# A decoder layer whose transposed scores take the negated maximum as one f16 number

**Trace summary.** The page is one execution under the profiler, slowest core; times in us unless marked ns, Lnnn a source line. Parts: engine busy times, 40 slices in busy tenths (PEclk is TensorE's granted clock), DMA queues, the critical chain, the costliest instruction groups (busy, mean ns, idle before and its releaser), DMA issues.

```text
span 903.8 us, 30306 instructions
## 1 busy us (share of the span) xinstructions
PE 830.6 (92%) x12379; PEld 673.9 (75%) x12379; DVE 658.9 (73%) x1361; ACT 512.3 (57%) x1084; POOL 275.5 (30%) x339
## 2 busy tenths in 40 slices
PE   5789999989999989999999999999996889999996
PEld 3567777777777767777777777867775568999995
DVE  5867677767777768787876778776874736488887
ACT  2346555656566546555665665556654533588773
POOL 5143224221612251225224421522250102233332
PEclk9999999999999999999999999999999879999999
DMA  7356544453555544554554545545457655666653
GB/s 216 110 154 165 165 122 150 123 171 114 154 144 150 155 134 129 155 149 148 153 161 134 156 146 160 160 125 156 133 171 253 221 190 168 190 201 208 180 172 93
DMA packets 90804, 143.30 MB, mean 159 GB/s; under 512 B 11346, under 2 KB 79506, under 8 KB 86832
## 3 DMA queue, kind: packets, MB, share of 16 engines
q1 hardware_dynamic: 86592, 132.59, 48.5%
q0 software_dynamic: 4080, 8.82, 3.8%
HBM read 101.60 MB, written 39.68 MB: 156 GB/s over the span
## 4 chain that ended last, share of the span: by engine, by line
PE 48%; DMA 23%; DVE 10%; ACT 7%; issue 6%; SPq 5%; DVEq 0%; POOLq 0%; POOL 0%; ACTq 0%
PE ps L1611 11%; DMA k_dram<-k_two 10%; DMA sums<-y_sb,g_token 9%; PE ps L1604 9%; PE ps L1685 6%; PE ps L1663 5%; PE ps L1627 4%; DMA k_st<-k_dram 4%; SPq L1075 3%; ACT k_two L1366 3%; PE ps L1921 3%; DVE negmax L506 2%; ACT pT L1393 2%; DVE k_two L500 2%; PE ps L1942 2%
## 5 line engine op out<-in xcount | busy, mean ns | idle before, releaser
L506 DVE TENSOR_REDUCE negmax<-ps 112x1 f32<-112x1500 f32 x121 | 207.4, 1714 | 43.6 <-PE ps L1627 42.8
L1393 ACT ACTIVATE pT<-ps 125x448 f32<-125x448 f32 x384 | 195.9, 547 | 25.6 <-PE ps L1663 21.7
L1224 POOL TENSOR_TENSOR ctx_lo<-ctx_raw,ctx_hi 128x250 fp32r<-128x250 f32 x188 | 130.5, 726 | 232.2 <-DVE ctx_hi L491 232.2
L1663 PE MATMUL ps<-qbd,k_st 98*128 98x112 f16 x1536 | 129.4, 216 | 14.9 <-ACT pT L1393 5.6
L1663 PEld LDWEIGHTS ps<-qbd,k_st 98*128 98x128 f16 x1536 | 87.3, 99 | 73.1 <-issue 23.9
L500 DVE SCALAR_TENSOR_TENSOR k_two<-ps,bk_sb,k_two 128x500 f16<-128x500 f32 x96 | 70.8, 737 | 88.4 <-ACT k_two L1366 88.4
L1366 ACT ACTIVATE k_two<-ps,bk_sb 128x500 f16<-128x500 f32 x96 | 65.0, 677 | 94.1 <-PE ps L1604 74.5
L1349 ACT COPY v_sb<-ps 125x512 f32<-125x512 f32 x96 | 56.4, 587 | 106.4 <-PE ps L1611 106.4
L1627 PE MATMUL ps<-k_st,qbd 96*112 96x500 f16 x363 | 98.0, 378 | 4.5 <-issue 4.5
L1685 PE MATMUL ps<-pT,v_sb 125*17 125x56 f32 x6144 | 92.1, 216 | 6.9 <-issue 6.9
L1685 PEld LDWEIGHTS ps<-pT,v_sb 125*17 125x17 f32 x6144 | 80.5, 99 | 23.1 <-issue 17.9
(11 more groups left out here) (260 smaller groups left out, 1507.7 us busy)
## 6 DMA issues: line engine op xcount, KB each, us to landing
k_st<-k_dram SPq DMA_DIRECT2D x288, 125.0 KB, 2.6
w_sb<-w SPq DMA_DIRECT2D x25, 1024.0 KB
ctx_raw<-ctx_T SPq DMA_DIRECT2D x48, 500.0 KB, 4.4
k_dram<-k_two SPq DMA_DIRECT2D x96, 250.0 KB, 3.8
xs<-zeros SPq DMA_DIRECT2D x28, 260.0 KB
w_sb<-w POOLq DMA_DIRECT2D x4, 1024.0 KB, 11.3
xg<-xs SPq DMA_DIRECT2D x21, 130.0 KB
a_x<-x_tok SPq DMA_DIRECT2D x8, 128.0 KB, 2.4
```

The source lines that it names most:

```text
L506: V.tensor_reduce(negmax[0:QW], ps[0:QW, BANK_S:BANK_S + CHUNKS, 0:MC], AX.XY, ALU.max, negate=True).then_inc(max_done, 1)
L1224: last = nc.gpsimd.tensor_tensor(ctx_lo[:, k, c2, a], ctx_raw[:, k, c2, a], ctx_hi[:, k, c2, a].bitcast(F32), ALU.subtract)
L1393: nc.scalar.activation(pT[0:MT, (PAIRS * b + p) % 3, TPC * g:TPC * g + TPC], ps[0:MT, BANK_T + n % 2, 0:TPC * QW].rearrange("p (t n) -> p ...
L1663: last = mm(ps[:, BANK_T + n % 2, QW * i:QW * i + QW], k_st[:, j, p, a:a + P], qbd[:, j, p].rearrange("p h s -> p (h s)"), start=True, sto ...
```

**Starting point.**

| | before |
|---|---|
| time, median of 3 runs | 899.84 us (897.57 to 906.31) |
| span of the profiled execution | 903.8 us |
| TensorE matmuls busy | 830.6 us (92%), x12379 |
| VectorE busy | 658.9 us (73%), x1361 |
| ScalarE busy | 512.3 us (57%), x1084 |
| GpSimd busy | 275.5 us (30%), x339 |
| chain that ended last | TensorE 48%, DMA 23%, VectorE 10%, ScalarE 7%, issue 6%, DMA queue 5% |

**Computes.**

```python
def _L0_xattn_ref(x, cond, wq, bq, wkv, bkv, wp, bp):      # x: 16 x 56 x 256, cond: 16 x 1500 x 256
    q = _qdq(x) @ _qdq(wq).T + bq
    kv = cond @ wkv.T + bkv
    k, v = jnp.split(kv, 2, axis=-1)                        # 16 heads of 16 numbers
    ...
    attn = jax.nn.softmax(jnp.einsum('bnhd,bmhd->bhnm', q, k) * scale, axis=-1)
    o = jnp.einsum('bhnm,bmhd->bnhd', attn, v).reshape(B, N, C)
    out = _qdq(o) @ _qdq(wp).T + bp
```

**Modification.** The shift of a query's scores is its negated maximum. Before, it was written as two f16 numbers: the maximum over 4,096, rounded, met by the constant 4,096 under the keys, and the remainder, met by the constant -1. After it, the first number alone remains. The extra rows of `qbd` and `k_st` become one instead of two (`KA` goes from 98 to 97), VectorE writes one column instead of two per pair, TensorE transposes 97 columns of `nm_row` instead of 98, and one of two constant rows is no longer set at the start. The number is the same for all keys of a query, and the sum of the exponentials carries the same shift.

```diff
-KA = KS + 2
+KA = KS + 1
...
-        nm_row = sb("nm_row", [P, KA], F16)
+        nm_row = sb("nm_row", [P, KA + 1], F16)
...
-            def row_halves(b, p):
-                n = PAIRS * b + p + 1
-                dve.wait_ge(max_done, n)
-                V.tensor_scalar(nm_row[0:QW, KS:KS + 1], negmax[0:QW], 1.0 / SHIFT, None, ALU.mult).then_inc(nm_hi_done, 1)
-                dve.wait_ge(nm_hi_done, n)
-                V.tensor_scalar(nm_row[0:QW, KS + 1:KA], nm_row[0:QW, KS:KS + 1], SHIFT, negmax[0:QW],
-                                ALU.mult, ALU.subtract).then_inc(nm_lo_done, 1)
+            def row_step(b, p):
+
+                dve.wait_ge(max_done, PAIRS * b + p + 1)
+                V.tensor_scalar(nm_row[0:QW, KS:KA], negmax[0:QW], 1.0 / SHIFT, None, ALU.mult).then_inc(nm_done, 1)
...
-            sp.wait_ge(set_pool, 13)
+            sp.wait_ge(set_pool, 12)
...
-            nc.gpsimd.memset(k_st[KS:KA, 0, 0, 0:M], -1.0).then_inc(set_pool, 1)
+            nc.gpsimd.memset(k_st[KS:KA, 0, 0, 0:M], SHIFT).then_inc(set_pool, 1)
             pool.wait_ge(set_pool, 12)
-            nc.gpsimd.memset(k_st[KS:KS + 1, 0, 0, 0:M], SHIFT).then_inc(set_pool, 1)
-            pool.wait_ge(set_pool, 13)
...
-                pe.wait_ge(nm_lo_done, PAIRS * b + p + 1)
+                pe.wait_ge(nm_done, PAIRS * b + p + 1)
...
-                nc.tensor.transpose(ps[0:KA, BANK_T + CHUNKS * p % 2, TPC * QW:TPC * QW + S].bitcast(F16), nm_row[0:QW],
+                nc.tensor.transpose(ps[0:KA, BANK_T + CHUNKS * p % 2, TPC * QW:TPC * QW + S].bitcast(F16), nm_row[0:QW, 0:KA],
                                     id_f16[0:QW]).then_inc(row_done, 1)
```

More of the change, by code:

```diff
@@ L270, in decoder_layer @@
         max_part = sem("max_part")
-        nm_hi_done = sem("nm_hi_done")
-        nm_lo_done = sem("nm_lo_done")
+        nm_done = sem("nm_done")
         row_done = sem("row_done")
@@ L730, in row_tails @@
             def row_tails():
-                dve.wait_ge(set_pool, 17)
+                dve.wait_ge(set_pool, 16)
                 V.tensor_reduce(p_back[:, 0:1], before16[:], AX.X, ALU.add).then_inc(tail_set, 1)
@@ L833, in batch @@
                             a_step(ak, t_next)
-                        row_halves(b_of, p_of)
+                        row_step(b_of, p_of)
                     if b == 0 and slot == 1:
@@ L903, in _ @@
             max_step(0, 0)
-            row_halves(0, 0)
+            row_step(0, 0)
             batch(0, 0, 0, 1, True, None)
@@ L1574, in weights_step @@
             def weights_step(n):
-                pe.wait_ge(set_pool, 16)
+                pe.wait_ge(set_pool, 15)
                 if n == 1:
@@ L1872, in _ @@
             pe.wait_ge(set_dve, 2)
-            pe.wait_ge(set_pool, 14)
+            pe.wait_ge(set_pool, 13)
             for c in range(4):
```

**Outcome.** Faster: a run takes 0.76% less time than it did.

| | before | after |
|---|---|---|
| median, side by side (20 runs each) | 903.52 us | 896.26 us |
| median, side by side a second time (23 and 12 runs) | 900.42 us | 896.97 us |
| VectorE busy in the profiled execution | 658.9 us, x1361 | 633.9 us, x1233 |

The ratio of after to before was 0.9924 (95% interval 0.9898 to 0.9949) in the first comparison and 0.996 (0.9927 to 0.9993) in the second: a small gain, 0.4% to 0.8% by the two values, 0.1% to 1.0% by their intervals. In microseconds that is 903.52 x 0.0076 = 6.9 us, and 900.42 x 0.004 = 3.6 us. All ratios here leave out a kernel's slow executions, so they can differ from the ratio of the two medians.

What follows compares the result with a forecast made beforehand. TensorE was taken to set the pace, so only part of its waits behind VectorE returns: about 1.5 us (transpose), 1 (copied row) and 1 (keys' second half), together about 3.5 us or 0.4%, giving 896.5 us, between 891 and 903 us.

Steps and rivals of the forecast that it cites:

- Mostly off the path: On VectorE: nearly all of the 27.7 us of 128 removed instructions lies off the path, as TensorE sets the pace.
- No time from the removed row: In TensorE's matmuls and ScalarE's copy: 97 rows instead of 98 save no streamed column, and the copy keeps its length.
- The row's earlier arrival: At TensorE's transpose and the scores behind it: shorter waits give about 1.5 us and perhaps another 1 us.
- the wait at the transpose: TensorE's 2.9 us in 7 waits for VectorE should mostly go, up to 0.25 us each: about 1.5 us.
- the wait for the copied row: TensorE's scores wait 5.3 us, 13 times; where the row was late it comes earlier, perhaps another 1 us.
- VectorE's work behind the row: The keys' second half holds TensorE 4.2 + 2.9 us in 14 waits; at most 3.5 us comes back, 1 counted.
- Transfers that collide: Key transfers meet context loads: four 3 us collisions in sixteen sequences end at 908 us; slower by over 1%: chance 0.06.

**Why the prediction was right in its number and wrong in its reason.**

**The outcome and its cause.** The change gained 0.4% to 0.8% (ratios 0.9924 and 0.996 in two comparisons) because VectorE has one 216 ns instruction less per pair of heads and starts the work behind it earlier. With four such instructions per pair added to the kernel after, the time was 1.0377 of before when they stood ahead of the row's transpose and 1.0395 when they stood behind its signal, where the transpose does not wait for them. With the one put back ahead of the transpose, the time was 1.0046 of before.

**The time.** The forecast was 896.5 us, with 891 to 903 us as the range; 896.26 us was measured. That closeness is partly luck. The kernel before ran at 903.52 us in that comparison and not at the 899.84 us from which the sum started, so the gain was 6.9 us and not 3.5 us; in the second comparison it was 900.42 x 0.004 = 3.6 us, as forecast, though by another road than the forecast's. (The forecast's own sum, 899.84 - 3.5, is 896.3 us.)

**Mostly off the path: right.** 128 instructions of 216 ns are 27.7 us of VectorE's time, and the time fell by 4 to 7 us. VectorE's waits for the keys' first half and for the scores grew from 88.4 to 102.5 us and from 42.8 to 47.6 us in one trace of after, so 18.9 us of what was removed turned into idle time of VectorE.

**No time from the removed row: right.** With 32 extra rows in place of one, 128 rows in all, the kernel took 897.06 us beside 896.97 us; the products stayed at 213 ns and the copy took 244 ns beside 246 ns.

**The row's earlier arrival: the step that failed.** The forecast put about 1.5 us on the wait at the transpose and about 1 us on the wait for the copied row, which ScalarE makes one step later. The first wait did fall, from 2.9 to 0.3 us, by more than forecast; the second rose, from 5.3 to 10.2 and 7.8 us in two traces. Most of the rise is in the last sequence, where the transpose had not waited, and the kernel with the instruction put back, whose row is late again, has 13.2 us at the same stop; so whether the wait moved on or only scattered stays open. What the early row gave is told by the times: with a second instruction placed behind the row's signal, the transpose's wait was as short, 0.3 us, and the time was 0.9994 (0.9958 to 1.0031) of before, and four instructions cost as much behind the signal as ahead of it. The early row gave no gain that can be measured.

**VectorE's work behind the row: the term that was under-weighed.** The forecast gave 1 us to the keys' second half, by the 7.1 us that TensorE waits for it; by the runs, nearly the whole gain of 4 to 7 us belongs to it and to VectorE's other work behind the row. In the traces of after this wait did not shrink (4.1 + 2.8 us and 3.6 + 3.8 us). Yet VectorE's later work is where the cost sits: with the four instructions behind the signal, TensorE's wait for the keys' second half rose from 3.6 to 15.4 us at one line, and that for the next tile's queries from 1.9 to 16.9 us (6.8 + 5.8 + 4.3). With the four ahead of the transpose, 18.2 us of waiting stood at the transpose, against 0.3 us with the four behind, and the time was the same. The list of direct waits shows where a delay surfaces, and not what an instruction costs; the gain of 4 to 7 us is to be found in none of its rows.

**Transfers that collide: not seen.** The strongest way to a slower kernel was that earlier stores and loads of the keys meet the context loads. The median landing of the key stores was 3.8 us before and 3.3 and 3.4 us in two traces of after, and that of the key loads 2.6 us in all three. TensorE's scores waited for a key load once in each trace of after, for 0.8 and 0.2 us, and not in before; ScalarE's waits for them were 17.7 us before and 23.6 and 18.5 us after. The time fell all the same, and no run shows the 3 us that the forecast gave to a collision.

**What stays open.** The size within 0.1% to 1.0%, and which of the works behind the row carries the gain. With both rows kept and only the instruction taken out, the time was 0.9987 (0.9953 to 1.0021) of before, which shows no gain and does not exclude 0.4%; taken by itself it would speak for the row, which the 32 rows refute. At equal granted clock, by an estimate from the times and clocks of the executions, this kernel is about 3 us below the one before (897.6 against 900.9 us), and the kernel with a second instruction behind the row's signal is level with it (900.8 us), which fits the cause above.

**What to carry to other kernels.**

Price an instruction removed from a feeding engine by what stands behind it in that engine's program, not only by the wait of the one consumer that the source shows: placed ahead of the signal or behind it, four extra instructions cost the same here. A wait that vanishes is not yet time gained: with the row early and VectorE as busy as before, the wait at the transpose was gone and no gain could be measured. For a difference below 1%, test the cause by a dose: four instructions gave 4% and 32 rows gave nothing, where the single steps lay in part within each other's intervals; and where a clock stands beside each execution, compare at equal clock.

**What the runs showed of the hardware.**

A VectorE instruction on one column costs more than half of what one on 256 columns does, and an operand read per partition (here one number per query or token) costs about as much for one column as for 256. Lines of VectorE in before (busy, mean ns); L522 and L592 take constants alone, L524 and L590 take such an operand:

```profile
L524 DVE TENSOR_SCALAR nm_row<-nm_row,negmax 112x1 f16<-112x1 f16 x128 | 27.7, 217 | 4.6
L522 DVE TENSOR_SCALAR nm_row<-negmax 112x1 f16<-112x1 f32 x128 | 20.0, 156 | 4.9
...
L590 DVE TENSOR_SCALAR a_q<-a_x,a_rsx 128x256 f32<-128x256 f32 x8 | 2.8, 354 | 0.3
L592 DVE TENSOR_SCALAR a_q<-a_q 128x256 f32<-128x256 f32 x8 | 2.4, 294 | 0.3
```

The Trainium skill, "VectorE: DVE Perf Modes", section on the errata of TRN2, says that such instructions pay a fixed extra cost each, whatever their size, and that many small ones pay it many times; this trace agrees, with 156 ns for 1 element a partition and 294 ns for 256, and with 217 and 354 ns where one operand is read per partition. That operand thus adds 60 ns at either size (217 - 156 and 354 - 294), in rows whose number types differ.

The granted TensorE clock in the last sequence, where TensorE pauses between pairs, is a mix of its two levels, 2.4 and 1.2 GHz, and differs from one execution to the next (0.73 and 0.80 in the two traces of after). The same seven pairs' stretch, in the kernel with the instruction put back and in the one with 32 rows:

```profile
706.80:736.20 29.40, 24.70 (x449) 16.87 (x452) 21.53 (x75) 14.33 (x32) 2.65 (x3) 0.71 0.63 221
```

```profile
700.20:726.50 26.30, 21.34 (x431) 13.81 (x432) 20.05 (x69) 13.98 (x32) 2.64 (x3) 0.89 0.60 216
```

At a mean clock of 0.71 the stretch took 29.4 us, at 0.89 it took 26.3 us: a spread of 3.1 us, about as large as the gain that was to be explained. Not all of it is the clock: the first stretch holds 449 matmuls and the second 431, and its kernel has one VectorE instruction more per pair. The Trainium skill, "TensorE: Matmul & The Clock Gate", section "The HAM clock gate", says that the array runs at half rate unless it has lately been busy; the trace agrees so far as the clock is 0.99 to 1.00 in the densely filled stretch before and lower in this one.
